# A two-block transformer layer with a routed feed-forward: router steps with one SBUF operand, and another order of the work on every engine

### What does this kernel compute?

```python
x = x + tanh(g_xattn) * cross_attention(layernorm(x), ctx)
h = layernorm(x)
h = h + self_attention(layernorm(h)) @ Wproj        # rotary, causal
flat = layernorm(h)                                 # 1024 x 128
gates = softmax(flat @ Wgate)                       # 8 experts
_, top_inds = top_k(gates, 2)
mask = one_hot_of(top_inds)                         # 1024 x 8
pos = cumsum(mask, axis=0) * mask - 1
keep = (pos < 256) & mask
exp_in[e, pos] = flat[token]                        # dropped where pos >= 256
exp_out = gelu(exp_in @ W1 + b1) @ W2 + b2
moe = sum over the two experts of exp_out[e, pos] * gate * keep
out = x + tanh(g_ffn) * (h + moe)
```

### What does the change do?

`positions` makes the token's place twice, side by side in 16 columns; to the second copy a further product adds the first queue row of each expert, out of a new constant. `pick` multiplies both with the choice, and `place` reads the queue row from the sum. The sums of two SBUF tensors in `choose` become reductions over one, and two steps in `place` and one in `x1_var` become pairs of one-column steps with scalar operands. The lists of tasks of all five engines are in another order, with other waits that follow from it; the idle products are 65 in place of 63, in other places. The diff is cut: of the lists only parts are shown.

```diff
     tables():
+                nc.vector.tensor_copy(starts_bf[:], cst[:, C_STARTS:C_STARTS + 2 * NE])
     x1_var(b):
-                nc.vector.scalar_tensor_tensor(out=ve_a[:, b, :], in0=cst[:, C_LNA:C_LNA + 2], scalar=mv_a[:, b, 1:2],
-                                               in1=cst[:, C_LNB:C_LNB + 2], op0=ALU.mult, op1=ALU.add).then_inc(a_var.sem, 1)
+                nc.vector.tensor_scalar(ve_a[:, b, 0:1], mv_a[:, b, 1:2], EPS, None, ALU.add)
+                nc.vector.tensor_scalar(ve_a[:, b, 1:2], mv_a[:, b, 1:2], 1.0 + EPS, EPS * EPS, ALU.mult, ALU.add).then_inc(a_var.sem, 1)
     choose(c):
-                nc.vector.tensor_tensor(r_mask[:, c, :], r_mk[:, 0, :], r_mk[:, 1, :], ALU.add).then_inc(choice_ready.sem, 1)
+                nc.vector.tensor_reduce(r_mask[:, c, :], r_mk[:].rearrange("p k e -> p e k"), AX.X, ALU.max).then_inc(choice_ready.sem, 1)
...
-                        nc.vector.tensor_tensor(r_sofar[:, c, :], r_sofar[:, c - 1, :], r_mask[:, c, :], ALU.add).then_inc(sofar_ready.sem, 1)
+                        nc.vector.tensor_reduce(r_sofar[:, c, :], r_mask[:, 0:c + 1, :].rearrange("p b e -> p e b"), AX.X,
+                                                ALU.add).then_inc(sofar_ready.sem, 1)
     pick(c), c < LAST:
-                    nc.vector.tensor_tensor(r_pm[:], r_mk[:], bank_c[:, 0:NE].unsqueeze(1).broadcast_to([P, TOPK, NE]),
-                                            ALU.mult).then_inc(picked.sem, 1)
+                    both = bank_c[:, 0:2 * NE].rearrange("p (v e) -> p v e", v=2)
+                    nc.vector.tensor_tensor(r_pm[:], r_mk[:].unsqueeze(2).broadcast_to([P, TOPK, 2, NE]),
+                                            both.unsqueeze(1).broadcast_to([P, TOPK, 2, NE]), ALU.mult).then_inc(picked.sem, 1)
     place(c):
-                nc.vector.tensor_reduce(r_pos[:, c, :], r_pm[:], AX.X, ALU.add).then_inc(pos_ready.sem, 1)
+                nc.vector.tensor_reduce(r_pos[:, c, :, :], r_pm[:], AX.X, ALU.add).then_inc(pos_ready.sem, 1)
                 pos_ready.wait(dve, c)
-                nc.vector.scalar_tensor_tensor(out=r_row[:], in0=r_idx[:, 0:TOPK], scalar=float(CAP), in1=r_pos[:, c, :],
-                                               op0=ALU.mult, op1=ALU.add)
-                nc.vector.scalar_tensor_tensor(out=r_drop[:], in0=r_pos[:, c, :], scalar=float(CAP),
-                                               in1=trash[:, c, :], op0=ALU.is_gt, op1=ALU.mult).then_inc(rows_ready.sem, 1)
+                for k in range(TOPK):
+                    last = nc.vector.tensor_scalar(r_drop[:, k:k + 1], r_pos[:, c, k, 0:1], float(CAP), trash[:, c, k:k + 1],
+                                                   ALU.is_gt, ALU.mult)
+                last.then_inc(rows_ready.sem, 1)
                 rows_ready.wait(dve, c)
-                nc.vector.tensor_tensor(r_slot[:, c, :], r_row[:], r_drop[:], ALU.max).then_inc(slots_ready.sem, 1)
+                for k in range(TOPK):
+                    last = nc.vector.tensor_scalar(r_slot[:, c, k:k + 1], r_pos[:, c, k, 1:2], r_drop[:, k:k + 1], None, ALU.max)
+                last.then_inc(slots_ready.sem, 1)
     positions(c) on TensorE:
+                both = bank_c[:, 0:2 * NE]
+                nc.tensor.matmul(both, ones_bf[:], starts_bf[:], start=True, stop=False)
                 if c > 0:
                     sofar_ready.wait(pe, c - 1)
-                    nc.tensor.matmul(bank_c[:, 0:NE], ones_bf[:], r_sofar[:, c - 1, :], start=True, stop=False)
+                    nc.tensor.matmul(both, ones_bf[:], r_sofar[:, c - 1, :].unsqueeze(1).broadcast_to([P, 2, NE]), start=False, stop=False)
                 choice_ready.wait(pe, c)
-                nc.tensor.matmul(bank_c[:, 0:NE], tri_bf[:], r_mask[:, c, :], start=(c == 0), stop=True).then_inc(pos_made.sem, 1)
+                nc.tensor.matmul(both, tri_bf[:], r_mask[:, c, :].unsqueeze(1).broadcast_to([P, 2, NE]), start=False, stop=True).then_inc(pos_made.sem, 1)
     the list of TensorE, from the scores of the last batch to the last experts:
-            keep_busy(2, bank_b[0], b_max[0], 6, 1); logits(6); scores_b(7)
-            keep_busy(3, bank_o, rope_done, 7); positions(6); keep_busy(27, bank_o, rope_done, 7); turn_b(7, 0, 1)
-            turn_b(7, 0, 0); project_v(7); keep_busy(2, bank_o, rope_done, 7); turn_b(7, 1, 1)
-            keep_busy(1, bank_b[1], b_max[1], 7, 1); turn_x(0); turn_b(7, 1, 0)
-            keep_busy(1, bank_b[1], b_max[1], 7, 1); hidden(0); turn_x(1); pv_b(7); hidden(1); output_b(7); turn_x(2)
-            expert_out(0); turn_x(3); turn_h2(7); hidden(2); turn_x(4); logits(7); hidden(3); expert_out(1)
...
+            keep_busy(7, bank_b[1], b_max[1], 6, 1); positions(6); keep_busy(3, bank_t[1], b_pT[1], 6, 2); scores_b(7)
+            keep_busy(20, bank_t[0], b_pT[0], 6, 2); turn_b(7, 0, 1); project_v(7)
+            keep_busy(1, bank_o, rope_done, 7); turn_b(7, 0, 0); keep_busy(3, bank_b[0], b_max[0], 7, 1); turn_x(0)
+            keep_busy(3, bank_b[0], b_max[0], 7, 1); hidden(0); turn_x(1); turn_b(7, 1, 1); turn_b(7, 1, 0); turn_x(2)
+            hidden(1); turn_x(3); hidden(2); turn_x(4); pv_b(7); expert_out(0); expert_out(1); output_b(7); hidden(3)
...
     the end of the list of VectorE:
-            collect(5); gates(); copy_last(); collect(6); collect(7); add_last(0); bias_last(1); add_last(1)
...
-            bias_last(6); mix(0); mix(1); add_last(6); bias_last(7); add_last(7)
+            collect(7); base_last(); choose(7); pick(7); base(); gates_last(); bias_last(0); add_last(0); bias_last(1)
...
+            mix(0); add_last(5); bias_last(6); mix(1); add_last(6); bias_last(7); add_last(7)
```

More of the change, by code:

```diff
@@ L41 @@
 C_TRASH = C_IOTA + 2 * NE
[L42 to L45, removed]
+C_FREE = C_TRASH + 2 * NB
+C_STARTS = C_FREE + QR
+NCONST = C_STARTS + 2 * NE
 S_GATE, S_BO, S_COLS = 0, 2, 2 + P
@@ L405, in _ @@
[L405 to L409, removed]
@@ new lines, in _ @@
+            copy_oT_a(5, 0); copy_q(7, 0); copy_k(6, 1); exps_a(6, 0, 1); exps_a(6, 0, 0); copy_v(5, 1)
+            copy_pT_b(3, 0, 0); copy_pT_b(3, 0, 1); exps_a(6, 1, 0); copy_pT_b(3, 1, 0); copy_pT_b(3, 1, 1)
+            exps_a(6, 1, 1); exps_b(4, 0, 0); exps_b(4, 0, 1); copy_k(7, 0); exps_b(4, 1, 1); exps_b(4, 1, 0)
+            copy_v(6, 1); copy_q(7, 1); copy_v(6, 0); copy_oT_a(6, 0); copy_pT_b(4, 0, 1); exps_a(7, 0, 1)
+            copy_pT_b(4, 0, 0); copy_pT_b(4, 1, 1); copy_pT_b(4, 1, 0); exps_b(5, 0, 0); exps_b(5, 0, 1)
@@ L535, in _ @@
+            gelu(0); copy_pT_b(7, 1, 1); copy_pT_b(7, 1, 0); gelu(1); gelu(2); gelu(3); gelu(4); gelu(5); gelu(6)
+            gelu(7); gelu_last(0); gelu_last(1); gelu_last(2); gelu_last(3); gelu_last(4); gelu_last(5); gelu_last(6)
+            gelu_last(7)
         @block.vector
@@ L719, in choose @@
                 mk_ready.wait(dve, c)
-                nc.vector.tensor_tensor(r_mask[:, c, :], r_mk[:, 0, :], r_mk[:, 1, :], ALU.add).then_inc(choice_ready.sem, 1)
+                nc.vector.tensor_reduce(r_mask[:, c, :], r_mk[:].rearrange("p k e -> p e k"), AX.X, ALU.max).then_inc(choice_ready.sem, 1)
                 if c < LAST:
                     choice_ready.wait(dve, c)
-                    if c == 0:
-                        nc.vector.tensor_copy(r_sofar[:, c, :], r_mask[:, c, :]).then_inc(sofar_ready.sem, 1)
-                    else:
-                        sofar_ready.wait(dve, c - 1)
-                        nc.vector.tensor_tensor(r_sofar[:, c, :], r_sofar[:, c - 1, :], r_mask[:, c, :], ALU.add).then_inc(sofar_ready.sem, 1)
+                    with nc.allow_low_precision(reason="counts up to 7 are exact"):
+                        nc.vector.tensor_reduce(r_sofar[:, c, :], r_mask[:, 0:c + 1, :].rearrange("p b e -> p e b"), AX.X,
+                                                ALU.add).then_inc(sofar_ready.sem, 1)
             def pick(c):
@@ L904, in turn_xn @@
             def turn_xn(a):
-                if a == 4:
-                    hT_ready.wait(pe, a - 4)
-                elif a == 5:
+                if a in (4, 5, 7):
+                    vs_ready.wait(pe, a - 4)
+                elif a == 6:
                     hT_ready.wait(pe, a - 3)
-                elif a == 7:
-                    h2T_ready.wait(pe, a - 6)
                 else:
@@ L919, in fill_q @@
                 if f == 0:
-                    if a in (2, 3, 6):
+                    if a in (0, 1, 7):
+                        a_max[0].wait(pe, a - 1, 1)
+                    elif a == 5:
                         k_ready[0].wait(pe, a)
-                    elif a in (5, 7):
-                        b_max[0].wait(pe, a - 3, 2)
                     else:
@@ L926, in fill_q @@
                 else:
-                    if a in (0, 3, 6):
-                        a_max[1].wait(pe, a, 1)
-                    elif a == 7:
+                    if a in (2, 4):
                         k_ready[1].wait(pe, a)
+                    elif a >= 6:
```

(215 more changed lines are left out.)

305 lines of the change are left out of this document (134 added, 171 removed).

### What did one profiled run look like?

How to read it: one execution, slowest core, us unless ns; L and a number is a source line. 1 busy time by engine, 2 the same in 40 slices (tenths; PEclk the granted TensorE clock), 3 DMA queues, 4 the chain that set the end, 5 groups by cost and what they waited for, 6 DMA issues and landing times.

```text
span 247.7 us, 6638 instructions
## 1 busy us (share of the span) xinstructions
PE 229.6 (93%) x2064; PEld 183.5 (74%) x2064; DVE 165.1 (67%) x912; ACT 172.2 (70%) x677; POOL 155.1 (63%) x180
## 2 busy tenths in 40 slices
PE   7597999999999999999998798989899799999994
PEld 2566779977878888877977676657533589999983
DVE  1256776758686888768888978898867245243346
ACT  2329975989999799989899399738507763454542
POOL 4264352753946968948899677987787603676500
PEclk9979999999999999999999799999999999999999
DMA  5950999000000000000000000000001600011152
GB/s 169 321 196 4 311 349 415 33 1 4 0 3 3 3 1 4 0 3 1 4 0 24 1 25 0 0 24 25 1 25 44 171 3 11 32 34 42 56 148 87
DMA packets 12307, 15.97 MB, mean 64 GB/s; under 512 B 1296, under 2 KB 9232, under 8 KB 12144
## 3 DMA queue, kind: packets, MB, share of 16 engines
q1 hardware_dynamic: 10304, 12.02, 14.2%
q0 software_dynamic: 960, 1.98, 2.2%
q10 hardware_dynamic: 1008, 1.56, 1.9%
HBM read 10.94 MB, written 4.60 MB: 63 GB/s over the span
## 4 chain that ended last, share of the span: by engine, by line
PE 71%; DVE 12%; ACT 7%; issue 4%; DMA 3%; POOL 1%; SPq 0%; DVEq 0%; ACTq 0%; POOLq 0%
PE bank L1027 8%; PE bank L980 6%; PE bank L1350 6%; PE bank L1365 6%; PE bank L960 6%; PE bank L935 5%; PE bank L1114 5%; PE bank L1186 5%; PE bank L1152 5%; PE bank L1172 5%; ACT p_b L472 3%; PE bank L1075 3%; DMA wk_sb<-in_Wk 3%; ACT p_a L464 2%; PE bank L1213 2%
## 5 line engine op out<-in xcount | busy, mean ns | idle before, releaser
L472 ACT ACTIVATE p_b<-sm_b,nmax_b 128x128 f32<-128x128 f32 x128 | 49.5, 393 | 13.8 <-DVE nmax_b L594 13.8
L329 POOL TENSOR_TENSOR p_a<-p_a,rec_a 128x512 f32<-128x512 f32 x32 | 33.4, 1056 | 31.3 <-DVE rec_a L601 31.2
L464 ACT ACTIVATE p_a<-sm_a,nmax_a 128x128 f32<-128x128 f32 x128 | 49.6, 393 | 1.0 <-DVE nmax_a L585 0.5
L334 POOL TENSOR_TENSOR p_b<-p_b,rec_b 128x512 f32<-128x512 f32 x32 | 32.9, 1040 | 7.2 <-DVE rec_b L605 7.1
L585 DVE CUSTOM_DVE_ANT_0 sm_a<-bank,mask_all 128x128 f32<-128x128 f32 x128 | 28.8, 286 | 9.9 <-PE bank L1027 9.2
L594 DVE CUSTOM_DVE_ANT_0 sm_b<-bank,causal_bf 128x128 f32<-128x128 f32 x128 | 28.6, 286 | 4.0 <-PE bank L1075 3.9
L479 ACT COPY pT_b<-bank 128x512 f32<-128x512 f32 x32 | 18.2, 583 | 10.2 <-PE bank L1152 10.2
L610 DVE COPY pT_a<-bank 128x512 f32<-128x512 f32 x32 | 21.4, 683 | 5.4 <-PE bank L1114 4.9
L472 ACT ACTIVATION_READ_ACCUMULATOR p_b<-sm_b,nmax_b 128x1 f32 x128 | 24.6, 192 | 0.0
L464 ACT ACTIVATION_READ_ACCUMULATOR p_a<-sm_a,nmax_a 128x1 f32 x128 | 24.5, 191 | 0.0
L495 ACT ACTIVATE hid<-bank,small_sb 128x256 f32<-128x256 f32 x32 | 13.0, 472 | 14.0 <-PE bank L1350 10.9
(11 more groups left out here) (147 smaller groups left out, 526.8 us busy)
## 6 DMA issues: line engine op xcount, KB each, us to landing
w_sb<-in_W SPq DMA_DIRECT2D x8, 512.0 KB, 7.8
queue_in<-blank SPq DMA_DIRECT2D x1, 1032.0 KB, 5.4
blank<-queue_in SPq DMA_DIRECT2D x8, 129.0 KB, 2.4
results<-blank SPq DMA_DIRECT2D x1, 1024.0 KB, 8.0
wq_sb<-in_Wq ACTq DMA_DIRECT2D x2, 256.0 KB, 4.8
wk_sb<-in_Wk SPq DMA_DIRECT2D x2, 256.0 KB, 7.2
wv_sb<-in_Wv SPq DMA_DIRECT2D x1, 512.0 KB, 9.7
wo_sb<-in_Wo SPq DMA_DIRECT2D x1, 512.0 KB, 10.1
```

The lines of the kernel that those rows point to most:

```text
L329: nc.gpsimd.tensor_tensor(p_a[:, r, c], p_a[:, r, c], rec_a[:, r, c, :].unsqueeze(2).broadcast_to([P, HC, P]), ALU.mult).then_inc(a_norm[c ...
L334: nc.gpsimd.tensor_tensor(p_b[:, r, c], p_b[:, r, c], rec_b[:, r, c, :].unsqueeze(2).broadcast_to([P, HC, P]), ALU.mult).then_inc(b_norm[c ...
L464: last = nc.scalar.activation(p_a[:, r, c, j, :], sm_a[:, r, c, j, :], ACT.Exp, scale=-1.0, bias=nmax_a[:, r, c, j:j + 1], accum_out=sum_a ...
L472: last = nc.scalar.activation(p_b[:, r, c, j, :], sm_b[:, r, c, j, :], ACT.Exp, scale=-1.0, bias=nmax_b[:, r, c, j:j + 1], accum_out=sum_b ...
```

### What were the times without the change?

| | before |
|---|---|
| median of 3 runs | 248.14 us |
| the profiled execution's own time | 249.54 us |
| its span in the profile | 247.7 us |
| TensorE busy (idle products included) | 229.6 us, 93% |
| ScalarE busy | 172.2 us, 70% |
| VectorE busy | 165.1 us, 67% |
| GpSimd busy | 155.1 us, 63% |
| mean granted TensorE clock | 0.986 |

### What did the forecast say?

The prediction took TensorE to bound the middle and the router's chain on VectorE to end last from 160 to 170 us. Sum: 248.1 - 1.5 - 0.8 + 0.8 = 246.6 us, between 243.8 and 249.8.

### Faster or slower?

Faster: a run takes 1.2% less time than it did.

The changed kernel takes 244.88 us (median of 5 runs, 244.33 to 247.67) against 248.14 us (5 runs, 247.76 to 248.67): ratio 0.9875, 95% interval 0.983 to 0.992.

A forecast was written before the change was run, and what follows sets the result against it.

The forecast's parts named there:

- Cheaper router steps: Router's chain on VectorE, late: row number, drop test and count cost 476 ns instead of 966, gaining 1.5 us over three chunks.
- The comparison that makes the choice keeps its price: Router on VectorE: the choice's comparison still reads two SBUF tensors, so its cost stays the same.
- The first expert ahead of the last transposes: TensorE before the experts, 5.5 us without needed work: starting the first expert earlier gains 0.8 us, limited by queue rows' return.
- 0.8 us given back in the reordered middle: Middle of the kernel: new waits from the new order cost 0.8 us.
- The feared other side: Solid TensorE stretch: two or three waits of about 1.68 us, perhaps a clock drop, ending at 250.5 us; slower 0.32.

### Why was the prediction right, and where its terms were off?

The forecast was 246.6 us, in a range of 243.8 to 249.8. The kernel takes 244.88 us, 3.3 us under the 248.14 of before: inside the range, but more than twice the gain of 1.5 us that was forecast. The cause has two parts that add up. The new router steps in the old order took the kernel to 0.9943 of its time (interval 0.9895 to 0.9992), the new order with the old steps to 0.9945 (0.9908 to 0.9982), and both together to 0.9875; the product of the two is 0.9888. The steps gain because VectorE waits less for GpSimd, the order because TensorE runs the first expert where it used to wait for GpSimd.

The two parts need not be equal. By the medians the order alone gives 1.8 us and the steps alone 1.3 us, but the order alone also kept the clock up more often (why is open). Among executions with a mean granted clock of 0.998 or more the kernel before takes 247.73 us, the order alone 246.81 us and the steps alone 245.85 us (the last from two executions), so there the order gives 0.9 us and the steps 1.9 us.

- **Cheaper router steps, forecast at 1.5 us, 0.5 us for each of the last three routed batches.** About right in size, and right that the gain is late; but the reason was not the forecast one, so the size is partly luck. With the steps alone the stretch from the scores of batch 5 to those of batch 7 fell from 39.9 to 37.6 us, and nothing was won ahead of it, where TensorE is solid. The medians fell by 1.3 us (248.62 to 247.35), and in the trace 1.3 us went again in a longer stretch before the first expert. The forecast took the mean of a step as its price. The mean of the row-number step, 440 ns, is a median of 161 ns and single executions up to 1,087 ns that end with the GpSimd operation beside them (161.78 and 161.76 us). In the stretch that got shorter the long executions were batch 2's choice sum (0.95 us), row number (1.09) and drop test (0.77) and batch 4's running count (0.90) and row number (0.60); the row numbers of the last two routed batches took 0.16 us each. The gain is waiting that is gone, not work taken away: the one-column steps that came in take 209 and 210 ns and not the forecast 153. How much each of the exchanged steps wins was not tried one by one.
- **The comparison that makes the choice keeps its price: right.** 4.6 us in eight executions before and after, one of them 2.63 us after and 2.71 us before.
- **The first expert ahead of the last transposes, forecast at 0.8 us.** The mechanism was right, the size too small. With the new order the time from batch 7's scores to the first expert fell from 13.2 to 10.4 us. Putting the expert's products behind the transposes again made it 13.0 us and the time 248.2 us, level with the kernel before; profiled execution against profiled execution that is 2.1 us, by the medians 3.3 us. The forecast held that the queue's rows come back too late to use the wait, and judged that by the kernel before. But GpSimd's new list ends the last scatter 2.9 us after batch 7's scores and not 6.5 us, and with the expert put back its input lay ready at 191.4 us while it began at 194.2 us. An expert behind the transposes has to wait for GpSimd's second pair of scalings of batch 7's probabilities, which ends 12.1 us after the scores before and 12.3 us after: the new order does not hasten this pair, TensorE only no longer waits for it ahead of the expert.
- **0.8 us given back in the reordered middle: wrong place.** With the order alone it is 130.3 us from batch 0's scores to batch 7's, against 130.9 us before, so the middle gave nothing back. The stall of 2.04 us at 135.5 us and the clock of 0.62 behind it, which the new order does not have, are not its main gain either: with work moved into the stall, the kernel before took as long as ever (ratio 1.0001, 0.9973 to 1.0028), with new waits of 0.62 and 0.97 us. What was given back lies at the end: GpSimd computes the last batch's exponential only after sending the last expert rows, the gates come late, and TensorE waits 1.54 us for the sum. The stretch from the last expert product to TensorE's end is 18.4 us in place of 15.0, 0.9 of it a product moved there. With the exponential moved ahead of the two sends it was 16.6 us and the kernel took 243.82 us. So the loss is shown in the trace; its price in the whole time, 1.1 us by the medians, rests on 4 runs.

The feared other side, waits in the solid stretch with a lower clock behind them, did not come. Its 250.5 us lay outside the stated range although slower was given a chance of 0.32, so the range was too narrow for the forecast's own rival. With the first expert put back, 2.6 of the 2.8 us of the late win were gone, so the rest of the new order wins about 0.3 us there by itself. Open is whether the expert's new place would win as much without that rest: GpSimd's scatters end earlier, and batch 7's row maxima start 1.3 us after its scores and no longer 2.8 us, because batch 6's positions now go ahead of the scores. Neither was tried alone.

### What carries over to other kernels?

Look at the longest execution of a cheap step and not at its mean: where it ends with an operation of another engine, the step waits, and its price is that of the neighbour. A wait that one engine cannot shorten is worth filling with work that is ready (here the first expert), and the list of an engine that only serves others needs the value which gates the end ahead of the bulk that nobody awaits yet.

### What was not expected of the hardware?

- Reading one SBUF tensor does not by itself keep a VectorE step from being held, that is from lasting until the GpSimd operation beside it ends: two steps of 128x8 with a scalar column took 2.85 us beside a pair of GpSimd's scalings (ended 135.30 and 135.12 us; the median of one such step is 230 ns) when the choice's comparison was rewritten with them, where the single step with two tensors had taken 2.71 us. The reductions (mean 171 ns, 128x16) and the one-column steps of the drop test and the slot (202 to 217 ns in 28 executions) show no held execution in the changed kernel; batch 1's four one-column steps ran from 140.42 to 141.13 us, inside a GpSimd operation that ran from 140.39 to 141.43 us. This agrees with the Trainium skill, "SBUF — State Buffer", section "Who interferes with whom", which counts `tensor_scalar` among the operations that can take the shared ports and says that `tensor_reduce` on this chip never contends.
- A held step can outlast several GpSimd operations in a row. In the changed kernel the comparison starts at 164.60 us and ends at 167.23 us, with the last of four GpSimd operations that run without a gap (167.20 us):

```profile
164.60 2.63 DVE L720 TENSOR_TENSOR r_mk<-cst,r_idx 128x16 f32<-128x16 f32 x1
```

```profile
163.93 2.04 POOL L337 TENSOR_TENSOR p_b<-p_b,rec_b 128x512 f32<-128x512 f32 x2
165.91 0.29 POOL L379 COPY h2s<-h2s 128x128 f32<-128x128 f32 x1
166.17 1.03 POOL L337 TENSOR_TENSOR p_b<-p_b,rec_b 128x512 f32<-128x512 f32 x1
```

- A lower granted clock at the start goes with about 3 us. In the changed kernel's profiled execution it is 1.00 until 9 us, 0.76 from 9 to 12 us and 0.50 (the 1.2 GHz level) from 12 to 15 us; TensorE had been busy 1.55 of 3 us from 6 to 9 us and 2.02 of 3 us from 9 to 12 us; the span is 245.9 us, against 242.5 to 243.1 us in the four executions with a mean clock of 1.00.
